# Up rows scaled in place and summed in fours through the identity; three PSUM banks for row scores and two for scores

**Profiler page.** The page is one execution under the profiler, slowest core; times in us unless marked ns, Lnnn a source line. Parts: engine busy times, 40 slices in busy tenths (PEclk is TensorE's granted clock), DMA queues, the critical chain, the costliest instruction groups (busy, mean ns, idle before and its releaser), DMA issues.

```text
span 9614.5 us, 233473 instructions
## 1 busy us (share of the span) xinstructions
PE 8454.9 (88%) x60756; PEld 4528.6 (47%) x60756; DVE 7610.0 (79%) x35762; ACT 5698.2 (59%) x14000; POOL 6386.8 (66%) x6660
## 2 busy tenths in 40 slices
PE   7899898899898898999889888998989889888883
PEld 3344444444444444444444444444434444444443
DVE  5888888886788888888578888888858888888883
ACT  1566666665466666666456666666636666666662
POOL 0277777776377777777447777777727777777777
PEclk8999999999899999999989999999989999999996
DMA  1133333334133333333323333333323333333333
GB/s 50 33 106 107 104 100 103 100 103 121 53 107 101 105 101 103 105 103 104 103 71 105 105 103 104 105 101 105 104 76 99 104 103 103 104 101 105 101 106 100
DMA packets 373698, 941.76 MB, mean 98 GB/s; under 512 B 112025, under 2 KB 155164, under 8 KB 372252
## 3 DMA queue, kind: packets, MB, share of 16 engines
q0 software_dynamic: 319488, 872.84, 31.9%
q1 hardware_dynamic: 52764, 52.02, 1.7%
HBM read 910.78 MB, written 13.63 MB: 96 GB/s over the span
## 4 chain that ended last, share of the span: by engine, by line
PE 59%; DVE 26%; issue 9%; POOL 4%; ACT 2%; DVEq 0%; DMA 0%; ACTq 0%; POOLq 0%; SPq 0%
PE bank L1189 17%; PE bank L1257 13%; PE bank L1209 9%; DVE mxp L858 9%; PE bank L1295 8%; POOL gathered L475 4%; PE bank L1104 3%; PE bank L1217 3%; DVE gathered L791 3%; PE bank L1054 2%; DVE xd L791 2%; DVE p L941 2%; PE bank L1231 1%; DVE b L934 1%; PE bank L1218 1%
## 5 line engine op out<-in xcount | busy, mean ns | idle before, releaser
L475 POOL DMA_INDIRECT gathered<-in_table,idx x6656 | 6386.6, 960 | 3212.3 <-issue 2006.5
L620 ACT ACTIVATE probs<-bank 128x512 f32<-128x512 f32 x5408 | 3170.1, 593 | 2854.6 <-PE bank L1295 2788.8
L858 DVE TENSOR_REDUCE mxp<-bank 128x1 f32<-128x512 f32 (+1 forms) x5824 | 3539.1, 639 | 1243.5 <-PE bank L1209 1179.1
L1189 PE MATMUL bank<-gathered,diag 128*128 128x128 f32 x13312 | 2644.6, 316 | 164.1 <-ACT diag L579 164.1
L1209 PE MATMUL bank<-key_stack,query_stack 96*128 96x512 bf16 (+1 forms) x5824 | 2106.8, 375 | 731.5 <-DVE mxp L858 635.5
L1189 PEld LDWEIGHTS bank<-gathered,diag 128*128 128x128 f32 x13312 | 1985.6, 204 | 1375.9 <-issue 726.1
L579 ACT ACTIVATE diag<-idf,gv 128x128 f32<-128x128 f32 x6656 | 2355.6, 392 | 116.2 <-DVE gv L837 92.1
L1295 PE MATMUL bank<-query_stack,key_stack 128*128 128x256 bf16 x10816 | 2126.9, 282 | 101.2 <-issue 101.2
L1257 PE MATMUL bank<-probs,values 128*32 128x256 f32 x21632 | 1971.2, 412 | 0.6
L791 DVE CUSTOM_DVE_ANT_0 gathered<-x2c,gathered 128x128 f32<-128x128 f32 x6656 | 1813.1, 282 | 144.9 <-DMA gathered<-in_table,idx 144.8
L1295 PEld LDWEIGHTS bank<-query_stack,key_stack 128*128 128x128 bf16 x10816 | 1057.2, 105 | 402.2 <-ACT probs L620 169.0
(11 more groups left out here) (136 smaller groups left out, 4934.4 us busy)
## 6 DMA issues: line engine op xcount, KB each, us to landing
gathered<-in_table,idx POOLq DMA_INDIRECT x6656
probs<-in_x SPq DMA_DIRECT2D x12, 1008.0 KB, 6.2
slab<-in_x SPq DMA_DIRECT2D x8, 1008.0 KB, 5.3
slab<-in_x SPq DMA_DIRECT2D x8, 952.0 KB, 5.0
hres<-h_rows SPq DMA_DIRECT2D x52, 128.0 KB
out_rows<-ostage SPq DMA_DIRECT2D x104, 64.0 KB
h_rows<-diag SPq DMA_DIRECT2D x24, 256.0 KB, 2.4
gathered<-in_conv_w SPq DMA_DIRECT2D x1, 640.0 KB
```

The source lines that it names most:

```text
L475: pool.indirect_dma_start(gat[:, (j % RING) * PAIR + k, :], None, table, bass.IndirectOffsetOnAxis(ap=idx[a][:, col:col + 1], axis=0),).th ...
L620: act.activation(probs[:, n % 4, :], XB[n % 3][:, :], ACT.Exp, scale=E ** -0.5)\
L858: dve.tensor_reduce(mxp[:, a, c:c + 1], RB[i % 2][:, 0:CW[c]], AX_X, ALU.max).then_inc(r_free, 1)
L1189: pe.matmul(UP[:, 0:D], diag[:, u % 8, :], gat[:, (j % RING) * PAIR + k, D:2 * D], start=(u % 64 == 0), stop=(u % 64 == 63)).then_inc(up_d ...
```

**Timings so far.**

| | before |
|---|---|
| median of three runs | 9606.18 us |
| profiled execution, its own time | 9616.33 us |
| span of its profile | 9614.5 us |
| PE busy | 8454.9 us (88%) |
| DVE busy | 7610.0 us (79%) |
| POOL busy | 6386.8 us (66%) |
| ACT busy | 5698.2 us (59%) |
| granted TensorE clock, mean share of full speed | 0.932 |

**Task.**

```python
h = _L0_tok_ref(x, conv_w, conv_b, lin_w, lin_b)
h = jnp.concatenate([h, txt], axis=1)                     # 4 x 3264 x 128
h = h + attention(_layernorm(h), Wq, Wk, Wv, ...)         # 8 heads of 16, softmax over 3264 keys
h = h + expert_rows(_layernorm(h), ...)

def expert_rows(queries, Wq, bq, keys, w_down_embed, w_up_embed):   # 8 heads, top 8 of 128 x 128
    sub_scores = jnp.einsum('nhcf,hcef->nhce', qh, keys)
    s, idx = jax.lax.top_k(sub_scores, K)
    ...
    indices = jnp.take_along_axis(all_idx, best_pos, axis=-1)
    w_down = w_down_embed[indices]
    w_up = w_up_embed[indices]
    x = jax.nn.gelu(jnp.einsum('nd,nhkd->nhk', q_tok, w_down))
    vals = x * jax.nn.softmax(best_s, axis=-1)
    out = jnp.einsum('nhk,nhkd->nd', vals, w_up)
```

**Change tried.** ScalarE no longer writes `diag`: it multiplies the gathered up row by its value and writes it over itself in the ring. TensorE sums four scaled rows with one matmul of the identity over 4 x 128 columns, into four quarters of the `UP` bank; for 64 rows that makes 16 matmuls instead of 64. VectorE adds the four quarters with a reduce, and then the residual. The ring place is freed by counts of such groups of four. The order of the ups in the steps of a head is new. Of the five banks that row scores (two) and scores (three) had, row scores take three in turn and scores two.

```diff
-DIAG_AT = (0, 0, 0, 2, 2, 1, 2, 1, 2, 1, 2, 1, 2)
-UP_AT = (0, 0, 0, 0, 0, 2, 1, 2, 1, 2, 2, 1, 1)
-UP_LATE = (2, 2, 0, 0, 0, 0, 0, 0, 0, 0, 0, 0, 0)
+SCALE_AT = (0, 0, 0, 2, 2, 1, 2, 1, 2, 1, 2, 1, 2)
+UP_AT = (0, 0, 0, 0, 0, 0, 1, 0, 1, 0, 0, 1, 0)
+UP_LATE = (0, 1, 0, 0, 0, 0, 0, 0, 0, 0, 0, 0, 0)
...
+def row_bank(g, h, i):
+
+
+    return (row_base(0 if zero(g) else 1, h) + i) % 3
...
+def sub_bank(a, c4, att):
+
+    return sub_index(1, a, c4, att) % 3
...
+        ROWS, SCORES = bank[0:3], bank[3:5]
...
-                        pool.wait_ge(up_done, f * PER_UP + (j - RING + 1) * PAIR)
+                        pool.wait_ge(up_done, f * PER_UQ + (j - RING + 1) * PAIR // QUAD)
...
-                def diags(j, f, i0, n):
+                def scale_rows(j, f, i0, n):
 
                     for k in range(i0, i0 + n):
                         if k == 0:
                             act.wait_ge(val_ready, f * NPAIR + j + 1)
-                        u = j * PAIR + k
-
-                        if not (zero(f) and u < 8):
-                            act.wait_ge(up_done, f * PER_UP + u - 7)
-                        act.activation(diag[:, u % 8, :], idf[:, :], ACT.Copy, scale=gv[:, j % 2, k:k + 1])\
-                            .then_inc(diag_ready, 1)
+                        row = gat[:, (j % RING) * PAIR + k, D:2 * D]
+                        act.activation(row, row, ACT.Copy, scale=gv[:, j % 2, k:k + 1]).then_inc(row_scaled, 1)
...
-                            act.activation(probs[:, n % 4, :], XB[n % 3][:, :], ACT.Exp, scale=E ** -0.5)\
+                            act.activation(probs[:, n % 4, :], SCORES[n % 2][:, :], ACT.Exp, scale=E ** -0.5)\
...
-                    dve.wait_ge(up_done, f * PER_UP + (a + 1) * 64)
+                    dve.wait_ge(up_done, f * PER_UQ + (a + 1) * 64 // QUAD)
 
                     if not zero(f):
                         dve.wait_ge(out_stored[a], f * 16)
                     dve.wait_ge(residual_kept, f + 1)
-                    dve.tensor_tensor(ostage[:, a, :], UP[:, 0:D], h1c[:, a, :], ALU.add).then_inc(out_ready, 1)
+                    dve.tensor_reduce(ostage[:, a, :], UP[:, :].rearrange("p (q d) -> p d q", q=QUAD), AX_X, ALU.add)\
+                        .then_inc(up_summed, 1)
+                    dve.wait_ge(up_summed, f * 2 + a + 1)
+                    dve.tensor_tensor(ostage[:, a, :], ostage[:, a, :], h1c[:, a, :], ALU.add).then_inc(out_ready, 1)
...
-                    dve.tensor_reduce(mxp[:, a, c:c + 1], RB[i % 2][:, 0:CW[c]], AX_X, ALU.max).then_inc(r_free, 1)
+                    dve.tensor_reduce(mxp[:, a, c:c + 1], ROWS[row_bank(n, h, i)][:, 0:CW[c]], AX_X, ALU.max).then_inc(r_free, 1)
...
-                    for k in range(k0, k0 + n):
-                        u = j * PAIR + k
+                    for q in range(k0, k0 + n):
+                        u = j * PAIR + q * QUAD
                         if u % 64 == 0:
 
                             if u:
-                                pe.wait_ge(out_ready, f * 2 + 1)
+                                pe.wait_ge(up_summed, f * 2 + 1)
                             elif not zero(f):
-                                pe.wait_ge(out_ready, f * 2)
-                        pe.wait_ge(diag_ready, f * PER_UP + u + 1)
-                        pe.matmul(UP[:, 0:D], diag[:, u % 8, :], gat[:, (j % RING) * PAIR + k, D:2 * D],
-                                  start=(u % 64 == 0), stop=(u % 64 == 63)).then_inc(up_done, 1)
+                                pe.wait_ge(up_summed, f * 2)
+                        pe.wait_ge(row_scaled, f * PER_UP + u + QUAD)
+                        s0 = (j % RING) * PAIR + q * QUAD
+                        pe.matmul(UP[:, :].rearrange("p (q d) -> p q d", q=QUAD), idf[:, :], gat[:, s0:s0 + QUAD, D:2 * D],
+                                  start=(u % 64 == 0), stop=(u % 64 == 64 - QUAD)).then_inc(up_done, 1)
...
-                    if not (zero(n) and h == 0 and i < 2):
-                        pe.wait_ge(r_free, row_base(n, h) + i - 1)
-                    pe.matmul(RB[i % 2][:, 0:CW[c]], qst[0:SROWS, h, a * P:(a + 1) * P], kst[0:SROWS, h, c * CH:c * CH + CW[c]],
+                    if not (zero(n) and h == 0 and i < 3):
+                        pe.wait_ge(r_free, row_base(n, h) + i - 2)
+                    pe.matmul(ROWS[row_bank(n, h, i)][:, 0:CW[c]], qst[0:SROWS, h, a * P:(a + 1) * P], kst[0:SROWS, h, c * CH:c * CH + CW[c]],
                               start=True, stop=True).then_inc(r_ready, 1)
...
-                            if n >= 3:
-                                pe.wait_ge(exp_done, g * PER_X + n - 2)
+                            if n >= 2:
+                                pe.wait_ge(exp_done, g * PER_X + n - 1)
...
-                                last = pe.matmul(XB[n % 3][:, k * Q:(k + 1) * Q], kst[:, h, t * P:(t + 1) * P], qst[:, h, :],
+                                last = pe.matmul(SCORES[n % 2][:, k * Q:(k + 1) * Q], kst[:, h, t * P:(t + 1) * P], qst[:, h, :],
```

More of the change, by code:

```diff
@@ L76 @@
 PER_UP = NPAIR * PAIR
+QUAD = 4
+PER_UQ = PER_UP // QUAD
 RING = 4
@@ L94 @@
 DOTS_LAG, UPS_LAG = 5, 6
-assert sum(R_LEAD) + sum(R_EARLY) == 2 * NCH and sum(D_AT) == sum(DIAG_AT) == sum(UP_AT) + sum(UP_LATE) == PAIR
+assert sum(R_LEAD) + sum(R_EARLY) == 2 * NCH and sum(D_AT) == sum(SCALE_AT) == QUAD * (sum(UP_AT) + sum(UP_LATE)) == PAIR
 GELU_C = 2.0 * 0.7978845608028654
@@ L199, in early_fusion @@
         probs = sb("probs", [P, 4, 2 * Q], F32)
-        diag = sb("diag", [P, 8, D], F32)
-        hrow = diag[:, :, :].rearrange("p (c t) d -> p c t d", c=2)
+        hrow = sb("hrow", [P, 2, 4, D], F32)
         slab = [sb(f"slab{i}", [P, 2 * PROWS + 2, IMG], F32) for i in range(1)]
@@ L346, in early_fusion @@
         val_ready = sem("val_ready")
-        diag_ready = sem("diag_ready")
+        row_scaled = sem("row_scaled")
         up_done = sem("up_done")
+        up_summed = sem("up_summed")
         out_ready = sem("out_ready")
@@ L649, in supertile @@
                                 gexp(j, f)
-                            diags(j, f, done, DIAG_AT[p])
-                            done += DIAG_AT[p]
+                            scale_rows(j, f, done, SCALE_AT[p])
+                            done += SCALE_AT[p]
                 if att and not ahead:
@@ L835, in gelu_val @@
                     if j > 1 or not zero(f):
-                        dve.wait_ge(diag_ready, f * PER_UP + (j - 1) * PAIR)
+                        dve.wait_ge(row_scaled, f * PER_UP + (j - 1) * PAIR)
                     dve.tensor_tensor(gv[:, j % 2, :], gz[:, 1, :], gz[:, 3, :], ALU.mult).then_inc(val_ready, 1)
                 def out_add(a, f):
-                    dve.wait_ge(up_done, f * PER_UP + (a + 1) * 64)
+                    dve.wait_ge(up_done, f * PER_UQ + (a + 1) * 64 // QUAD)
                     if not zero(f):
@@ L913, in sub_top @@
                     dve.wait_ge(r_ready, sub_index(n + 1, a, c4, att) + 1)
+                    scores = ROWS[sub_bank(a, c4, att)]
                     settled(dve)
@@ L916, in sub_top @@
                         h, c = 2 * c4 + i // 2, i % 2
-                        last = dve.max(s8[:, h, c, :], RB[c4 % 2][:, i * NE:(i + 1) * NE])
+                        last = dve.max(s8[:, h, c, :], scores[:, i * NE:(i + 1) * NE])
                     sstep(last)
@@ L921, in sub_top @@
                         h, c = 2 * c4 + i // 2, i % 2
-                        last = dve.max_index(i8[:, h, c, :], s8[:, h, c, :], RB[c4 % 2][:, i * NE:(i + 1) * NE])
+                        last = dve.max_index(i8[:, h, c, :], s8[:, h, c, :], scores[:, i * NE:(i + 1) * NE])
                     last.then_inc(r_free, 1)
@@ L1205, in row_chunk @@
                     a, c = i // NCH, i % NCH
-                    if not (zero(n) and h == 0 and i < 2):
-                        pe.wait_ge(r_free, row_base(n, h) + i - 1)
-                    pe.matmul(RB[i % 2][:, 0:CW[c]], qst[0:SROWS, h, a * P:(a + 1) * P], kst[0:SROWS, h, c * CH:c * CH + CW[c]],
+                    if not (zero(n) and h == 0 and i < 3):
+                        pe.wait_ge(r_free, row_base(n, h) + i - 2)
+                    pe.matmul(ROWS[row_bank(n, h, i)][:, 0:CW[c]], qst[0:SROWS, h, a * P:(a + 1) * P], kst[0:SROWS, h, c * CH:c * CH + CW[c]],
                               start=True, stop=True).then_inc(r_ready, 1)
                 def sub_chunk(a, c4):
-                    pe.wait_ge(r_free, sub_index(g, a, c4, att) - 1)
+                    pe.wait_ge(r_free, sub_index(g, a, c4, att) - 2)
                     pe.wait_ge(x2t_ready, g)
-                    pe.matmul(RB[c4 % 2][:, :], x2t[:, a * P:(a + 1) * P], w_s[:, c4 * 512:(c4 + 1) * 512], start=True, stop=False)
-                    pe.matmul(RB[c4 % 2][:, :], ones3[:, :], brow[:, c4 * 512:(c4 + 1) * 512], start=False, stop=True)\
+                    scores = ROWS[sub_bank(a, c4, att)]
```

(4 more changed lines are left out.)

**Predicted.** GpSimd's gathers were taken as the bound, 161 of 168 us a supertile. TensorE's savings would shorten the heads to that cap, removing 240 of 290 us of index waiting: 9365 us, between 9290 and 9520.

**After the run.** Faster: a run takes 3.0% less time than it did.

The changed kernel takes 9314.44 us (median of 4 runs, 9311.68 to 9317.77), the kernel before 9603.95 us beside it (4 runs, 9595.59 to 9618.8): ratio 0.9697, 95% interval 0.968 to 0.9714, 290 us less. The span of the profiled execution is 9312.5 us, the mean granted clock 0.942.

A forecast was written before the change was run, and what follows sets the result against it.

The forecast's parts named there:

- The gathers are the floor: GpSimd, steady supertiles: 128 gathers at 1.26 us take 161 of 168 us, which caps what shorter heads can win.
- the wait for indices: GpSimd waiting for the next gather indices: 696.3 us, less its first 406.2, leaves 290 us that can be won.
- busy time and three waits: GpSimd, whole span: busy 6386.6 us plus waits for issue, indices and ring places make 9599 of 9614.5 us.
- The size: Whole kernel: 240 of the 290 us of index waiting expected to go, giving 9365 us, between 9290 and 9520.
- the wait for ring places: Build stages: GpSimd's 509.4 us of waiting for free ring places was to stay but for a little.
- The sums in fours would take 700 us off TensorE, 13 us for a supertile: TensorE's up sums: 0.86 us replaces 1.28, saving 0.42 us for each of 1664 groups.
- The third row bank lets TensorE and VectorE drift apart: Row scores in the heads: a third bank lets the two engines drift further apart; no size given.
- Two score banks as the danger: Heads: ScalarE's delays stop TensorE at once, 0.3 us for each of 416 heads, about 9730 us; chance of slower 0.08.

**Why the prediction had the time right and the cause wrong.**

**The main cause.** The kernel is 290 us faster because row scores have a third PSUM bank. With the banks changed and the up rows summed one by one, as before, the kernel took 9319 us, with the whole change 9314, with the kernel before 9604. With two row banks and two score banks it took 9615 us, beside 9611 for the kernel before, so the gain is the third row bank's. With two banks TensorE could write a row chunk only after VectorE had taken the maximum two chunks back, and VectorE, which does its selections and dot products in a fixed order between the maxima, was then often late, or early and waiting. VectorE's waits for row scores were 1179 us with two banks and 619 with three.

**The gathers are the floor: right.** The prediction read that GpSimd's gathers, each with the issue time behind it, take 161 us of the 168 us of a supertile, though the page gives GpSimd only 66% busy, and that a change that doesn't touch them can win little more than the wait for indices, 290 us. (Its other argument, that busy time and three waits add up to 9599 of 9614.5 us, shows no limit: any engine's busy and idle time add up to the span.) After the change 129 gathers fill 161.2 us, and from 3000 to 3500 us no gather waits for indices. With every other gather left out the changed kernel fell from 9314 to 8873 us: the heads could do more, and the gathers hid it. The Trainium skill, Perfetto Trace Analysis, section Identifying the Most-Contended Engine, says to take the engine with the highest occupancy, and not to judge TensorE by its matmul busy time. The second half agrees: 86% busy TensorE was not the limit of the changed kernel. The first half would have pointed at VectorE, 82% busy there, over GpSimd at 69%; the issue time of 0.30 us behind each gather of 0.95 us made the difference, and it is not counted as busy.

**The size: nearly right, and by luck.** The prediction expected 240 of the 290 us to go, 9365 us. Of the 290 us, 246 went; the longest wait for indices, at the start, fell by 18 us (406 to 388), and the wait for ring places, taken as nearly fixed, by 53 us (509 to 457; why, no run shows). The gathers themselves took 14 us more. How these waits split is loose: the kernel with two row and two score banks, 4 us from the kernel before, had 43 us less of the one and 40 more of the other. The cap gives the same gain to whatever makes the heads over 7 us shorter. The reason given for that, the sums in fours, brought under 2 us a supertile; alone it gave 9528 us, outside the stated range. That the third row bank came in the same change is what made the time right.

**The sums in fours would take 700 us off TensorE, 13 us for a supertile: the step that failed.** One matmul over 512 columns was to replace four over 128 (four single ups), at 0.42 us less for each of 1664 groups. With the fours alone (and the new order of these sums in the steps) the kernel took 9528 us, 79 us less, and with half of the gathers left out 88 us less (9459 to 9371), under 2 us for each of 52 supertiles. The term was mis-sized first: it set 0.64 us for two single ups against 0.86 us for 512 columns, both taken from one place of the chain. Two microseconds earlier the same chain has another of these matmuls over 512 columns, at 1.06 us:

```profile
3220.33 1.06 PE bank L1217 x2
```

Over 3000 to 3400 us, by the time from each start to the next start or idle, a single up took 0.30 us in the kernel before (608 matmul instructions, two for each up, 90.4 us), thus 1.19 us for four, and a four 1.03 us in the kernel with the fours alone (156 instructions, 80.5 us). That is 0.16 us saved and not 0.42: some 260 us for 1664 groups. A usual one stands in the timeline of that kernel (start us, us, instructions):

```profile
3310.43 1.12 PE L1204 MATMUL bank<-gathered,idf 128*128 128x512 f32 x2
3311.39 0.38 PE L1311 MATMUL bank<-query_stack,key_stack 128*128 128x256 bf16 x2
```

It holds TensorE for 0.96 us before the scores begin; the average also has those at the lower clock in it. And most of what is really saved wasn't in the way: TensorE reached its next waits earlier. With the fours alone its weight loads waited 1338 us for VectorE's maxima instead of 1262, and 556 us for ScalarE's exponentials instead of 310.

**The third row bank lets TensorE and VectorE drift apart: named, and given no price.** This is the term that made the result. The rows for it were there: the kernel before had 1179 us of VectorE waiting for row scores and 635 us of TensorE's matmuls waiting for maxima, each for the other. Two engines that wait for each other through two buffers were here the sign of a buffer too few. The Trainium skill, Perfetto Trace Analysis, section Optimization Strategy, says that the same gap coming back over a stretch can mean too little SBUF or PSUM for the next tile; these runs agree, 702 us for one bank once the gathers are out of the way. About two thirds of that is TensorE's busy time, 8437 to 7959 us with the same 60756 matmul instructions, at a granted clock of 0.939 against 0.974; the rest, 224 us, is idle time. The clock can account for at most half of the 702 us: by an estimate from these means (twice the missing share, of 9459 and of 8757 us) TensorE ran 1154 us of the one kernel and 455 us of the other at the 1.2 GHz level, and it loses at most half of such time, 350 us. What else went from the busy time is not shown; the weight loads' waits for maxima, which in part run beside matmuls, fell from 1249 to 554 us. That a wait can be paid twice, once as idle time and once in the clock, one place suggests. In the kernel with the new banks alone TensorE was busy 5.52 us of 8, with waits of 1.22 and 1.26 us for VectorE; the clock fell in these 8 us, and over the next 8 it was 0.50, the 1.2 GHz level. Two single ups held TensorE for 0.55 us a little earlier and for 1.01 us right after the waits:

```profile
3208.00:3216.00 8.00, 5.52 (x36) 2.56 (x33) 7.81 (x30) 4.38 (x11) 6.17 (x7) 0.73 0.37 108
3216.00:3224.00 8.00, 7.28 (x40) 4.02 (x42) 4.48 (x17) 2.37 (x5) 5.87 (x8) 0.50 0.37 107
...
3203.01 0.71 PE L1201 MATMUL bank<-gathered,diag 128*128 128x128 f32 x4
3203.56 0.38 PE L1307 MATMUL bank<-query_stack,key_stack 128*128 128x256 bf16 x2
...
3210.93 0.39 PE L1221 MATMUL bank<-key_stack,query_stack 96*128 96x512 bf16 x1 [1.22 <-DVE mxp L870]
3212.58 0.40 PE L1236 MATMUL bank<-idb,mneg 128*32 128x128 bf16 x2 [1.26 <-DVE mneg L881]
3212.91 1.22 PE L1201 MATMUL bank<-gathered,diag 128*128 128x128 f32 x4
3213.92 0.63 PE L1307 MATMUL bank<-query_stack,key_stack 128*128 128x256 bf16 x2
```

**Two score banks as the danger: no.** The prediction's way to a slower kernel was 0.3 us a head, 9730 us, from the lost score bank. Alone it measured 9615 against 9611 us. ScalarE waits for TensorE's scores (2789 us in the kernel before) far more than TensorE's weight loads wait for its exponentials (310 us).

**Left open.** With three row banks and half of the gathers the fours make the kernel slower, 8757 to 8873 us, with TensorE waiting 484 us for maxima and not 350. The weight loads' waits for exponentials grew too, from 335 to 649 us. A four holds TensorE 1.03 us where the one or two single ups of a step held it 0.30 or 0.59, and the ups of a head stand in 4 of its 13 steps and no longer in 10. Which of the two costs the 116 us was not separated.

**What to carry to other kernels.**

Add an engine's issue time to its busy time before calling it idle: GpSimd, 66% busy, was occupied 8393 of 9614 us with the issue time, and 161 of 168 us in the steady part. What was left there, its wait for indices, gave the size of the gain whatever its cause. When a change has two parts, price each from its own rows; here the part with the obvious saving gave 79 us and the spare buffer between two engines that waited for each other gave 288 of the 290. Behind a floor a second part looks free, and only lifting the floor, here by leaving out half of the gathers, showed that the fours cost time once the banks are there.

**What was not expected of the hardware.**

A matmul over 512 columns in float32 saves little against four over 128: 1.03 us against 1.19 on average, though each of the four has its own weights to load. And the granted clock went with the waits between the engines: 0.939 with two row banks, 0.974 with three, the same matmuls and half of the gathers, so that up to half of what the buffer gained there (350 of 702 us, by the estimate above) may have come through the clock.
